# Attention output divided on VectorE, and a reordered start, hand-over and end

**Profile.** How to read it: one execution, slowest core, us unless ns; L and a number is a source line. 1 busy time by engine, 2 the same in 40 slices (tenths; PEclk the granted TensorE clock), 3 DMA queues, 4 the chain that set the end, 5 groups by cost and what they waited for, 6 DMA issues and landing times.

```text
span 849.9 us, 14296 instructions
## 1 busy us (share of the span) xinstructions
PE 811.4 (95%) x5424; PEld 519.0 (61%) x5424; DVE 671.8 (79%) x1093; ACT 482.6 (57%) x929; POOL 153.9 (18%) x173
## 2 busy tenths in 40 slices
PE   4799999999999999999999999999988999999996
PEld 4687888887876433333333333333367888888885
DVE  5888778787699999999999999995067786675854
ACT  3544333332442788888888888888844343332322
POOL 2441202021011033332222222211120202020200
PEclk9999999999999999999999999999999999999999
DMA  8017200000040422223333222411000000000000
GB/s 271 26 51 308 88 1 1 1 2 0 1 88 1 77 39 38 40 38 88 88 88 89 39 39 39 127 58 60 9 1 2 1 1 25 0 26 1 1 25 25
DMA packets 18596, 40.45 MB, mean 48 GB/s; under 512 B 4640, under 2 KB 12128, under 8 KB 16480
## 3 DMA queue, kind: packets, MB, share of 16 engines
q1 hardware_dynamic: 18336, 39.14, 17.6%
q10 hardware_dynamic: 192, 0.39, 0.2%
HBM read 16.29 MB, written 10.49 MB: 32 GB/s over the span
## 4 chain that ended last, share of the span: by engine, by line
PE 87%; DVE 5%; ACT 4%; issue 2%; DMA 1%; POOL 0%; SPq 0%; DVEq 0%; ACTq 0%
PE front_ps L1454 16%; PE front_ps L1437 13%; PE max_ps L1397 7%; PE ffn_gate_ps L48 5%; PE ffn_gate_ps L50 5%; PE ffn_out_ps L634 5%; PE ffn_gate_ps L49 5%; PE ffn_out_ps L636 5%; PE ffn_out_ps L635 5%; PE ffn_up_ps L48 3%; PE ffn_up_ps L50 3%; PE ffn_up_ps L49 3%; ACT probs L1540 2%; PE ffn_mix_ps L618 2%; PE ffn_up_ps L366 1%
## 5 line engine op out<-in xcount | busy, mean ns | idle before, releaser
L1603 DVE TENSOR_REDUCE maxima<-max_ps 128x2 f32<-128x1024 f32 x256 | 311.1, 1223 | 20.4 <-PE max_ps L1397 17.6
L1540 ACT ACTIVATE probs<-front_ps 128x512 f32<-128x512 f32 x512 | 277.4, 597 | 34.3 <-PE front_ps L1437 24.1
L745 ACT ACTIVATE ffn_tanh<-ffn_gate_ps 128x512 f32<-128x512 f32 x96 | 57.4, 598 | 218.9 <-PE ffn_gate_ps L50 218.9
L1454 PE MATMUL front_ps<-probs,values 128*32 128x256 f32 x2048 | 163.4, 391 | 4.9 <-ACT mixed_t L1545 4.4
L979 DVE SCALAR_TENSOR_TENSOR ffn_gated<-ffn_tanh,ffn_gate_ps 128x512 f32<-128x512 f32 x96 | 65.7, 685 | 76.2 <-ACT ffn_tanh L745 76.2
L1454 PEld LDWEIGHTS front_ps<-probs,values 128*32 128x32 f32 x2048 | 40.9, 107 | 96.5 <-issue 51.5
L1361 POOL TENSOR_TENSOR inverse_sum<-turned,minus_one 128x16 f32<-128x16 f32 x16 | 46.6, 2914 | 277.0 <-ACT turned L1552 277.0
L1437 PE MATMUL front_ps<-q_stack,k_stack 49*128 49x512 f32 x256 | 94.7, 447 | 0.7 <-ACT attn_out L1176 0.7
L1397 PE MATMUL max_ps<-ffn_xlo,ffn_xhi 48*128 48x512 f32 x256 | 93.9, 448 | 0.0
L1437 PE MATMUL front_ps<-ffn_xhi,ffn_xlo 49*128 49x512 f32 x256 | 91.5, 455 | 0.0
L1397 PE MATMUL max_ps<-k_stack,q_stack 48*128 48x512 f32 x256 | 88.2, 455 | 0.2
(11 more groups left out here) (185 smaller groups left out, 1255.4 us busy)
## 6 DMA issues: line engine op xcount, KB each, us to landing
split_weights<-block SPq DMA_DIRECT2D x8, 1024.0 KB, 10.3
block<-split_weights SPq DMA_DIRECT2D x8, 1024.0 KB, 4.9
q_stack<-block SPq DMA_DIRECT2D x48, 64.0 KB, 2.3
ffn_xhi<-block SPq DMA_DIRECT2D x48, 64.0 KB, 2.3
ffn_xlo<-block SPq DMA_DIRECT2D x48, 64.0 KB, 2.3
k_stack<-block SPq DMA_DIRECT2D x42, 64.0 KB, 2.3
x_sb<-in_x SPq DMA_DIRECT2D x4, 512.0 KB, 7.6
out<-x_sb SPq DMA_DIRECT2D x4, 512.0 KB, 2.9
```

Of the source, the lines that this page charges most:

```text
L1454: mm = pe.matmul(mixed_ps[strip:strip + STRIP, at:at + HALF // 2], values[g % SLOTS][:, kt, j, :], probs[:, (g * KEY_TILES + kt) % PROBS, ...
L1540: act.activation(probs[:, tile % PROBS, j, half * HALF:(half + 1) * HALF], score_ps[:, n % RING, :], ACT.Exp, scale=SCORE_SCALE).then_inc( ...
L1603: v.reduce_max(maxima[:, g % 2, m // 2, m % 2, :], max_ps[:, m % 2, :, :], axis=AXIS_X).then_inc(pair_max, 1)
```

**Timings so far.**

- median of 3 runs: 851.93 us (851.41 to 853.49)
- profiled execution, its own time: 851.68 us
- its span: 849.9 us
- TensorE busy: 811.4 us (95%)
- VectorE busy: 671.8 us (79%)
- ScalarE busy: 482.6 us (57%)
- GpSimd busy: 153.9 us (18%)
- granted clock, mean; 20 to 40 us; 40 to 60 us: 0.995; 0.91; 1.00
- TensorE busy in 0:20, 20:40, 40:60 us: 8.30, 14.92, 20.00 us
- TensorE busy in 420:510 us (attention): 88.90 of 90 us
- TensorE busy in 600:660 us (into the second block): 52.98 of 60 us
- TensorE busy in 830:850 us (end): 13.00 of 20 us

**Task.**

```python
def ffn(h):                              # h: 2048 tokens x 256
    mlp = (silu(h @ gate_w) * (h @ up_w)) @ down_w               # 1024 wide
    routing = two products of h with W_q and keys, top 8 of each half
    scores, indices = top 8 of the sums of pairs                 # 512 experts
    ew = silu(sum(h * down_embed[indices])) * softmax(scores)
    return mlp + sum(ew * up_embed[indices])
def attn(h):                             # 16 heads of 16, with low-rank updates of q, k, v, o
    q, k, v = (h @ W.T + b + 0.5 * (h @ B.T) @ A.T for each of q, k, v)
    return lora_o(softmax(q @ k.T / 4) @ v)
x = x + 0.5 * ffn(layernorm(x))
x = x + attn(layernorm(x))
x = x + 0.5 * ffn(layernorm(x))
```

**Modification.**

- The division of a group's turned values (reciprocal of the sums, two products) moves from GpSimd to VectorE, reads the ring's slot in PSUM directly, and ScalarE's copy of it goes. It stands before pair 10 of the maxima two groups on; the slot is free once the division is done. GpSimd's power of minus one becomes VectorE's reciprocal.
- In the second half-step of a group, the matmul pair for the maxima is split around the first mix.
- At the start VectorE takes the low part of "gate0" as well as "up0"; GpSimd subtracts in steps of 256 columns, and its "gate1" waits for the fifth normalized pair; x is loaded before "late0" and the pieces behind it; the fifth and sixth pair are normalized and turned a unit later, and the last early rows product stands behind unit 0.
- Into the second block the low-rank update is issued ahead of the last group's turn, eleven instead of twelve outputs run ahead of the first turn, and adds, statistics and normalizations are in another order.
- At the end of the second block the last four down products stand behind the last unit.

```diff
     PIECES = ("gate0", "up0", "late0", "gate1", "up1") + tuple(f"late{i}" for i in range(1, JT))
-    ON_VECTOR = "up0"
+    ON_VECTOR = ("gate0", "up0")
...
         sp.wait_ge(self.hi_done, len(self.PIECES))
-        sp.wait_ge(self.lo_done, len(self.PIECES) - 1)
-        sp.wait_ge(self.lo_done_on_vector, 1)
+        sp.wait_ge(self.lo_done, len(self.PIECES) - len(self.ON_VECTOR))
+        sp.wait_ge(self.lo_done_on_vector, len(self.ON_VECTOR))
         for i, part in enumerate(self.blocks):
...
         engine.wait_ge(self.hi_done, self.PIECES.index(piece) + 1)
-        done = self.lo_done_on_vector if piece == self.ON_VECTOR else self.lo_done
+        done = self.lo_done_on_vector if piece in self.ON_VECTOR else self.lo_done
         engine.tensor_tensor(lo, self.raw[piece], hi.bitcast(F32), ALU.subtract).then_inc(done, 1)
+    def subtract_in_steps(self, pool, piece):
+
+        hi, lo = self.views(piece)
+        raw = self.raw[piece]
+        steps = [(slice(i * DIM, (i + 1) * DIM),) for i in range(2)]
+        if not piece.startswith("late"):
+            steps = [(k,) + at for k in range(KT) for at in steps]
+        pool.wait_ge(self.hi_done, self.PIECES.index(piece) + 1)
+        for at in steps:
+            part = (slice(None),) + at
+            step = pool.tensor_tensor(lo[part], raw[part], hi[part].bitcast(F32), ALU.subtract)
+        step.then_inc(self.lo_done, 1)
+
     def order_on_gpsimd(self, piece):
-        return [p for p in self.PIECES if p != self.ON_VECTOR].index(piece)
+        return [p for p in self.PIECES if p not in self.ON_VECTOR].index(piece)
...
-        if piece == self.ON_VECTOR:
-            pe.wait_ge(self.lo_done_on_vector, 1)
+        if piece in self.ON_VECTOR:
+            pe.wait_ge(self.lo_done_on_vector, self.ON_VECTOR.index(piece) + 1)
         else:
...
     DOWN_LAG, HIDDEN_RING, SPLIT_RING = 2, 3, 3
+    DOWNS_BEHIND = 0 if first else 2
     SCORE_STEPS, SCALE_STEPS = 11, 3
...
         OUTPUT_ORDER = [b * JT + h * EARLY_PAIRS + j for h in range(2) for b in range(2) for j in range(EARLY_PAIRS)]
-        OUTPUTS_AHEAD = 12
+        OUTPUTS_AHEAD = 11
...
-        TURN_AT = {0: 4, 1: 5, 8: 6, 9: 7}
-        ROWS_AT = {3: 4, 4: 5, 10: 6, 11: 7}
-        HI_AT = {0: 4, 1: 5, 8: 6, 9: 7}
-        ROUTES_AT = {4: 4, 5: 5, 11: 6, 12: 7}
-        LO_AT = {0: 4, 1: 5, 9: 6, 10: 7}
+        TURN_AT = {1: 4, 2: 5, 8: 6, 9: 7}
+        ROWS_AT = {4: 4, 5: 5, 10: 6, 11: 7}
+        HI_AT = {1: 4, 2: 5, 8: 6, 9: 7}
+        ROUTES_AT = {5: 4, 6: 5, 11: 6, 12: 7}
+        LO_AT = {1: 4, 2: 5, 9: 6, 10: 7}
         XN_AT = {2: 6, 3: 7}
...
                 load_x(2)
-                for piece in PIECES[:6]:
+                for piece in PIECES[:2]:
                     weights.load(sp, dram, piece)
...
                 load_x(3)
+                for piece in PIECES[2:6]:
+                    weights.load(sp, dram, piece)
                 raw.load(sp, dram)
...
                 project.update_on_tensor(pe, mix_ps[:, 1, :])
+                attn["turn_last"](pe)
...
-                for i in range(OUTPUTS_AHEAD + 1):
+                for i in range(OUTPUTS_AHEAD):
                     output(i)
             turn(0)
+            if not first:
+                output(OUTPUTS_AHEAD)
             for j in range(1, EARLY_PAIRS):
+                turn(j)
                 if not first:
                     output(OUTPUTS_AHEAD + j)
-                    if j == EARLY_PAIRS - 1:
-                        output(TILES)
-                turn(j)
                 rows_product(j - 1)
-            rows_product(EARLY_PAIRS - 1)
-            if not first:
+            if first:
+                pe.wait_ge(n.lo_done, EARLY_PAIRS)
+            else:
+                output(TILES - 1)
+                output(TILES)
+                rows_product(EARLY_PAIRS - 1)
                 pe.wait_ge(project.x_done, TILES)
...
                 unit(u)
+                if first and u == 0:
+                    rows_product(EARLY_PAIRS - 1)
                 if u in TURN_AT:
...
                     raw.update_on_tensor(pe, i, mix_ps[:, i % 2, :])
-                if u >= DOWN_LAG:
+                if DOWN_LAG <= u < UNITS_ALL - DOWNS_BEHIND:
                     if u % UNITS == DOWN_LAG and u > UNITS:
...
                     proj.product_on_tensor(pe, m, up_ps[:, m, :])
-            for u in range(UNITS_ALL - DOWN_LAG, UNITS_ALL):
+            for u in range(UNITS_ALL - DOWN_LAG - DOWNS_BEHIND, UNITS_ALL):
                 down(u)
...
                                ACT.Copy).then_inc(fold_out, 1)
+                for piece in weights.ON_VECTOR:
+                    weights.round_on_scalar(act, piece)
             else:
...
             high_parts(0)
-            if first:
-                weights.round_on_scalar(act, PIECES[0])
             for j in range(1, EARLY_PAIRS):
...
                     output(OUTPUTS_AHEAD + j)
-                    if j == EARLY_PAIRS - 1:
-                        output(TILES)
                 high_parts(j)
-                if first:
-                    weights.round_on_scalar(act, PIECES[j])
+                if first and j == 2:
+                    weights.round_on_scalar(act, PIECES[2])
                 routes_out(j - 1)
-            routes_out(EARLY_PAIRS - 1)
+            if first:
+                weights.round_on_scalar(act, PIECES[3])
+            else:
+                output(TILES - 1)
+                output(TILES)
+                routes_out(EARLY_PAIRS - 1)
             for u in range(UNITS_ALL):
                 gate_tanh(u)
+                if first and u == 0:
+                    routes_out(EARLY_PAIRS - 1)
                 if step_beside(u, (2, 4)) is not None:
...
             def split(piece):
-                weights.subtract(pool, piece)
+                weights.subtract_in_steps(pool, piece)
...
             if first:
-                split("gate0")
                 split("late0")
...
             if first:
+                pool.wait_ge(n.xn_done, (EARLY_PAIRS + 1) * PAIR_TILES)
                 split("gate1")
...
                 v.wait_ge(rows_out, j + 1)
-                if first and j == 0:
-                    v.wait_ge(weights.lo_done, weights.order_on_gpsimd("gate0") + 1)
                 pair_sums(c, jp, 0)
...
                 project.sum_on_vector(v, mix_ps[:, 1, :])
-
-                def output(i):
+                attn["divide_last"](v)
+
+                def add(i):
                     project.add_on_vector(v, i, x_sb[:, OUTPUT_ORDER[i], :], output_bank(i))
+
+                def look_at(i):
                     v.wait_ge(project.x_done, i + 1)
...
                 for i in range(TILES // 2):
-                    output(i)
+                    add(i)
+                    look_at(i)
                 counted = 2 * TILES + TILES // 2
...
             variances_on_vector(v, n, stats, lambda a: tiles_across(a, 0), 0)
-            if not first:
-                for i in range(TILES // 2, OUTPUTS_AHEAD):
-                    output(i)
-            normalize(0)
-            normalize(1)
-            for j in range(EARLY_PAIRS):
-                if first and j == 2:
-                    look(1)
-                if first and j == 3:
-                    look(3)
-                if not first:
-                    output(OUTPUTS_AHEAD + j)
-                if first and j == 1:
-                    weights.subtract(v, "up0")
-                low_parts(j)
-                if j + 2 < EARLY_PAIRS:
-                    normalize(j + 2)
+            if first:
+                normalize(0)
+                normalize(1)
+                weights.subtract(v, "gate0")
+                normalize(2)
+                low_parts(0)
+                normalize(3)
+                weights.subtract(v, "up0")
+                low_parts(1)
+                look(1)
+                low_parts(2)
+                low_parts(3)
+                look(3)
+            else:
+                add(8)
+                add(9)
+                normalize(0)
+                add(10)
+                normalize(1)
+                for i in (8, 9, 10):
+                    look_at(i)
+                for j in range(EARLY_PAIRS):
+                    add(OUTPUTS_AHEAD + j)
+                    if j + 2 < EARLY_PAIRS:
+                        normalize(j + 2)
+                    low_parts(j)
+                    look_at(OUTPUTS_AHEAD + j)
+                add(TILES - 1)
+                look_at(TILES - 1)
             v.wait_ge(keep["stats_done"], counted + TILES // 2)
             variances_on_vector(v, n, stats, lambda a: tiles_across(a, 1), 1)
-            normalize(EARLY_PAIRS)
-            normalize(EARLY_PAIRS + 1)
+            if not first:
+                normalize(EARLY_PAIRS)
+                normalize(EARLY_PAIRS + 1)
             for u in range(UNITS_ALL):
                 unit(u)
+                if first and u < 2:
+                    normalize(EARLY_PAIRS + u)
                 if u:
...
```

(97 more changed lines are left out.)

**Estimate beforehand.** TensorE is seldom idle for long, so only shortening its waits or slowing its neighbours was taken to count; 6 + 2.5 + 3.5 + 0.9 = 12.9 us of 851.9, so about 839.5 us, range 834.5 to 847.

**After the run.** Change in run time: -1.0%.

The changed kernel takes 842.94 us (842.80 to 845.77, 4 runs) against 852.71 us (851.41 to 867.17, 4 runs) for the kernel before, run beside it; the ratio is 0.9898, 95% interval 0.9868 to 0.9928. The profiled execution took 841.0 us by its span, against 849.9.

A forecast was written before the change was run, and what follows sets the result against it.

The forecast's parts named there:

- 6 us there: Start of the kernel: about 4 us back from VectorE and GpSimd slowing each other, about 2 us from the clock.
- 4 us from normalizations that no longer run slowly beside GpSimd: Start: VectorE's normalizations and GpSimd's large subtractions slow each other, TensorE waits 4.53 us; about 4 us back.
- 2 us from a clock that doesn't fall: Start, 20 to 40 us: granted 0.91 of the clock before; without a gap, about 2 us more.
- Attention: 2.5 us expected: Attention: division moved to VectorE and wait for the copied mix hidden; 2.5 us counted, as VectorE keeps almost no slack.
- the 0.3 us wait for the copied mix: Attention: the reordered first of a pair hides about 0.3 us a group, at most 4.5 us over 15 groups.
- The other step: Attention: reciprocal and two products fit barely into VectorE's 1.3 us idle a group, at an estimated 0.8 us.
- The feared stall on the ring's bank: Attention: VectorE's write-out holds a bank, stalling TensorE about 1 us in each of 16 groups: 855 us; slower 0.05.
- Hand-over into the second block: 3.5 us expected: Into the second feed-forward block: filled and smaller waits, adds alternating with normalizations; 3.5 us counted.
- the earlier update: Into the second block: the update fills the 0.81 us wait for the mixed copy, and VectorE's sum comes earlier.
- half of TensorE's 7 us of idle time: Into the second block: 3.5 us won of the 7 us that TensorE idles from 600 to 660 us.
- The wait for the first normalized pair, expected to shrink: Into the second block: TensorE's wait of 1.62 us for the first normalized pair shrinks.
- End: 0.9 us expected: End of the second block: the last two units no longer wait for the last low part, 0.9 us.

**Why the prediction was right, and where its parts were off.**

**The main cause is the start, worth about 7 us of the 8.9 us between the two traces.** The prediction expected 6 us there, 4 us from normalizations that no longer run slowly beside GpSimd and 2 us from a clock that doesn't fall; measured were 7.15 us. TensorE waited 4.3 us less for VectorE, the fall of the clock near 33 us went (1.7 us), and the same matmuls near 20 us took 1.2 us less, which the prediction did not name. With the start alone put back, attention's first mix came 6.9 us later and the kernel took 850.5 us at its quickest, against 842.8 with the change and 851.4 before. With only GpSimd's subtractions whole again and unguarded, two normalizations, 0.73 us when alone, took 4.83 us beside 4.75 us of subtractions, and 3.2 us of the gain went. With only the low part of gate0 back on GpSimd 1.45 us went, with only the two turns early again 0.85 us. These sum to 5.5 of 6.9 us; the other 1.4 us was not isolated, and the clock is the likely holder: only with the whole start put back did it fall to 0.91 between 20 and 40 us, as before, a loss of 1.7 us of work. Argued, not shown.

The cause was named right but told too softly: in the traces the two instructions don't both run a little slower side by side, the one that starts second ends behind the first, by 0.15 to 0.60 us. A normalization of 0.41 us that meets GpSimd's subtraction of 2.35 us ends 0.15 us behind it, and the sum of the routes, which adds two SBUF inputs in 0.68 us when alone, took 1.76 us and ended 0.55 us behind GpSimd's 1.32 us. GpSimd's instruction is held too: in the trace after, a step that began 0.17 us behind the sum of the routes (0.69 us there) took 1.12 us instead of about 0.7. Not every VectorE instruction is held: statistics of one SBUF tile took 0.41 us beside a running subtraction, as alone, and so did low parts, with one input in PSUM, at 0.68 us. So what counted for the normalizations is the length of a single GpSimd instruction, 2.35 us for 1024 columns and about 0.7 us for 256: one of them took 2.42 us beside the first and 0.81 us beside the second. The prediction also saw only the 4.53 us gap near 30 us and not that the first gate product would be 3.9 us earlier, to which a wait of 2.04 us near 19 us gave its share: there a normalization stood 2.56 us beside GpSimd's subtraction for gate0, and after the change that wait is gone.

**Attention: 2.5 us expected, 0.24 us measured.** The step that failed is the one that took the 0.3 us wait for the copied mix as time to be won. Splitting the pair of maxima matmuls around the mix hid the wait and broke up couples of matmuls that start at the same instant (two couples in 0.67 us), and made the weight load of one of them wait 0.2 us for VectorE: two half-steps grew from 2.48 to 2.82 us, which is what they took before with the wait in them. With the split taken back the wait was 0.29 us a group again and a group still took 20.95 us, as with it. The other step held: the division takes 0.75 us of VectorE a group (0.8 us estimated), and as that same 20.95 us shows against 20.96 us before, its move to VectorE costs TensorE nothing. The feared stall on the ring's bank did not come: weight loads wait 0.4 us a group for the division, but no matmul does.

**Hand-over into the second block: 3.5 us expected, 0.27 us measured.** The first product came 1.1 us sooner, as the earlier update promised. The step that failed took half of TensorE's 7 us of idle time as time to be won. The idle time from the last mix to the first gate product did not shrink: 6.07 us before, 6.33 us after, and 6.08 us with the old hand-over put back. The wait for the first normalized pair, expected to shrink, grew from 1.62 to 2.37 us, since TensorE now has ten products ahead of that turn instead of twelve and runs out of work sooner. Behind it the waits changed their cause more than their size, 3.20 us in all before and 3.69 after: before, 1.48, 0.86 and 0.86 us for rows that ScalarE gathers; after, 1.17 us for a normalization, twice 0.87 us for a low part, and 0.78 us for gathered rows. The low part frees the bank for the next turn, and in VectorE's order it stands behind an add that waits for TensorE's last product; the turns came 3.5 us apart (626.41, 629.92 and 633.42).

The clock did not hide a gain. At the same mean granted clock of 0.95 this part took 34.93 us before, 34.66 us after and 34.60 us with the old hand-over put back. A fall of the clock costs the new order 1.5 us (34.66 against 33.15 us with the same idle time). The old one was not traced without a fall; if a fall costs it as much, the two are within 0.3 us of each other at full clock, which is an estimate and not shown.

**End: 0.9 us expected, 1.15 us measured**, from the first turned mix of the second block to the last updates of x: 161.52 us before and 160.37 us after, and 161.52 us again with the last down products put back beside the units.

The sum of 12.9 us came out at 8.9 us between the traces. (Taken off 851.9 it gives 839.0 us, not the 839.5 us that the prediction states.) The time of 842.94 us lies in the range of 834.5 to 847 because the largest term had its cause right; that its size came out 1.15 us above the expected 6 us owes to those 1.2 us near 20 us, which were not foreseen; two of the four terms, 6 of the 12.9 us, came to about 0.5 us.

**What to carry to other kernels.**

When a VectorE instruction shows several times its usual duration (here 2.42 us instead of 0.41), look which GpSimd instruction ends at the same moment (here one of 2.35 us, 0.15 us earlier): it may have waited for all of it. Shorten that one, move it, or let it wait. A wait in front of an instruction is only worth its length if what fills it costs nothing, and if no other wait takes its place: see first which matmuls start at the same instant, and keep them next to each other (here two half-steps took 2.48 us with the couples whole and 2.82 us with one split). And compare parts of two kernels by the start of the same instruction in both, together with the granted clock, before a difference of 1 us is put down to code.

**What the runs showed of the hardware.**

- A normalization on VectorE took 0.41 us when no GpSimd subtraction ran, 2.42 us beside GpSimd's subtraction of 2.35 us (before, two in a row, each ending 0.15 us behind its subtraction), and 0.80 to 0.81 us beside steps of 256 columns of 0.72 to 0.78 us (gate0 back on GpSimd, four in a row). Beside a subtraction of 1.27 us the statistics of one tile took 0.41 us (before, at 22.01 us), and beside one of 1.28 us a low part with an input in PSUM took 0.67 us (whole subtractions, at 19.65 us), both as long as without it.
- Score and maxima matmuls of 512 columns with 49 and 48 rows, whose tiles the kernel reads from row 0 on in one and from row 64 on in the other, start within 0.01 us of each other: two couples in a row took 0.67 us at a granted clock of 1.00, a couple between two mixes 0.44 us. The feed-forward block's matmuls of 512 columns with 128 rows start 0.23 us apart (after, 100 to 103 us).
- After the same idle time of 2.37 us the granted clock stayed at 1.00 in two of six traces and fell in four: a part of 33.14 us took 34.66 us in one of them and 35.40 to 35.84 us in three.
- In two traces with the same code at the start, the four matmuls of the turn near 16.7 us took 1.03 us (the change) and 0.67 us (hand-over and end put back).
